# Cross attention of a two-layer decoder: full-height score products, and the same products in two 64-row strips

**Profiler page.** One profiled execution on the slowest core, in us unless ns is written; L12 is line 12 of the kernel. 1 busy time (PEld: TensorE's weight loads), 2 busy tenths in 40 slices (PEclk: granted clock), 3 DMA queues, 4 the chain that ended last, 5 costly groups with the idle time before them and its releaser, 6 DMA issues. The chain is left out here.

```text
span 3857.8 us, 114321 instructions
## 1 busy us (share of the span) xinstructions
PE 3194.4 (83%) x45355; PEld 2338.7 (61%) x45355; DVE 2560.9 (66%) x3986; ACT 2097.1 (54%) x4956; POOL 1013.5 (26%) x1240
## 2 busy tenths in 40 slices
PE   7894889998998998973338885689998998999996
PEld 5663666666666666652237774466666666666664
DVE  5654776666766776748864655667676766776773
ACT  5552566666666666662214341366665666666665
POOL 3232323322332332201100001323322332232210
PEclk9996999999999999996668786799999999999998
DMA  0004556556555555520010000666556555665642
GB/s 21 14 17 94 115 125 123 112 116 125 120 115 124 122 118 119 118 44 13 27 45 9 16 12 23 137 121 125 110 115 126 119 111 117 124 117 114 129 79 61
DMA packets 288582, 346.89 MB, mean 90 GB/s; under 512 B 138770, under 2 KB 201274, under 8 KB 287962
## 3 DMA queue, kind: packets, MB, share of 16 engines
q1 hardware_dynamic: 281530, 336.70, 42.1%
q10 hardware_dynamic: 6560, 3.28, 0.3%
HBM read 248.69 MB, written 90.73 MB: 88 GB/s over the span
## 5 line engine op out<-in xcount | busy, mean ns | idle before, releaser
L580 DVE TENSOR_REDUCE xa_max_parts<-xa_m_bank 100x2 f32<-100x964 f32 x1536 | 1732.7, 1156 | 792.1 <-PE xa_m_bank L387 789.4
L491 ACT ACTIVATE xa_probs<-xa_s_bank 128x400 f32<-128x400 f32 x3072 | 1469.0, 505 | 775.8 <-PE xa_s_bank L401 716.2
L401 PE MATMUL xa_s_bank<-xa_q_exp,xa_kop 128*128 128x200 bf16 x6144 | 941.7, 256 | 13.6 <-ACT xa_probs L491 11.6
L387 PE MATMUL xa_m_bank<-xa_kop,xa_q_max 128*100 128x482 bf16 x3072 | 916.9, 382 | 5.4 <-DVE xa_max_parts L580 4.1
L401 PEld LDWEIGHTS xa_s_bank<-xa_q_exp,xa_kop 128*128 128x128 bf16 x6144 | 508.6, 100 | 397.5 <-issue 131.5
L420 PE MATMUL xa_o_bank<-xa_probs,xa_v_op 128*9 128x100 f32 x24576 | 699.4, 256 | 0.0
L420 PEld LDWEIGHTS xa_o_bank<-xa_probs,xa_v_op 128*9 128x9 f32 x24576 | 508.2, 93 | 151.6 <-issue 105.4
L615 POOL TENSOR_TENSOR xa_rstd<-xa_var_eps,xa_expo 100x1 f32<-100x1 f32 x64 | 34.9, 545 | 1217.8 <-DVE xa_var_eps L567 1217.8
L387 PEld LDWEIGHTS xa_m_bank<-xa_kop,xa_q_max 128*100 128x100 bf16 x3072 | 334.1, 129 | 25.1 <-DVE xa_max_parts L580 16.1
L371 PE MATMUL xa_misc<-xa_wv,xa_ctx_v 96*128 96x128 f32 x1536 | 254.3, 288 | 49.2 <-DVE xa_shift L534 48.4
L371 PEld LDWEIGHTS xa_misc<-xa_wv,xa_ctx_v 96*128 96x128 f32 x1536 | 217.3, 191 | 104.0 <-DVE xa_shift L534 63.7
(11 more groups left out here) (223 smaller groups left out, 3518.9 us busy)
## 6 DMA issues: line engine op xcount, KB each, us to landing
k_scratch<-xa_kparts SPq DMA_DIRECT2D x128, 541.5 KB, 6.0
xa_kop<-k_scratch SPq DMA_DIRECT2D x512, 135.4 KB
xa_kop<-k_scratch SPq DMA_DIRECT2D x512, 90.2 KB
xa_ctx_k<-ctx_t SPq DMA_DIRECT2D x64, 541.5 KB, 6.5
xa_ctx_v<-ctx_t SPq DMA_DIRECT2D x64, 541.5 KB, 7.8
xa_kop<-k_scratch SPq DMA_DIRECT2D x512, 45.1 KB
xa_q_max<-q_scratch SPq DMA_DIRECT2D x128, 75.0 KB, 3.8
xa_q_exp<-xa_shift SPq DMA_DIRECT2D x512, 0.8 KB
```

The source lines that it names most:

```text
L387: last = pe.matmul(m_bank[u % 2][0:Q, j, 0:MW], q_max[:, par, h, :], kop[:, par, h // 2, k0:k0 + MW], start=True, stop=True)
L401: last = pe.matmul(s_bank[s % 2][:, Q * j:Q * (j + 2)], kop[:, par, h // 2, 128 * t:128 * (t + 1)], q_exp[:, par, h:h + 2, :], start=True, ...
L491: nc.scalar.activation(probs[:, s % NP, :], s_bank[s % 2][:, 0:4 * Q], ACT.Exp, scale=SCALE).then_inc(exp_done, 1)
L580: nc.vector.tensor_reduce(parts[:, 2 * u:2 * u + 2], m_bank[u % 2][0:Q, :, 0:MW], AX.X, ALU.max).then_inc(max_taken, 1)
```

**Timings so far.**

| | us |
|---|---|
| median of 3 runs | 3877.64 |
| lowest and highest | 3843.37, 3878.17 |
| profiled execution, its own time | 3859.7 |
| span of its profile | 3857.8 |
| TensorE matmuls busy | 3194.4 (83%) |
| TensorE weight loads busy | 2338.7 (61%) |
| VectorE busy | 2560.9 (66%) |
| ScalarE busy | 2097.1 (54%) |
| GpSimd busy | 1013.5 (26%) |

**Reference program.**

```python
q = (x @ Wq).reshape(B, N, HEADS, hd).transpose(0, 2, 1, 3)
k = (context @ Wk).reshape(B, M, HEADS, hd).transpose(0, 2, 1, 3)
v = (context @ Wv).reshape(B, M, HEADS, hd).transpose(0, 2, 1, 3)
scores = jnp.einsum('bhid,bhjd->bhij', q, k) * scale
scores = jnp.where(context_mask[:, None, None, :], scores, max_neg)
attn = jax.nn.softmax(scores, axis=-1)
out = jnp.einsum('bhij,bhjd->bhid', attn, v)
out = out.transpose(0, 2, 1, 3).reshape(B, N, DIM)
return out @ Wo
```

**Modification.** The query operands lose their zeros: `q_max` and `q_exp` hold 8 slots of 100 queries in place of 16, with the even head of a pair in the lower strip of 64 partitions and the odd one in the upper. Every product of scores now contracts over the 51 partitions of one strip. A score step takes four heads of one strip, with four matmuls of 100 columns and four weight loads, in place of two matmuls of 200 columns that take a pair each. The chunks go through the heads of the other strip, and TensorE's program alternates one chunk and one score step. `kop` is loaded by strip and by four pairs. Uses of `misc` that were spread over two units are made in one, always after the second of a unit pair's first two score steps or the third of the four; their units move a little. The rows of x and the context for the key projection are requested in the step before the one that reads them. The waits of the score steps and chunks each also count up a semaphore (`passed`). The output weights' rows are reordered on the host to the new order of the heads, and the template of the query operand is half as wide (not shown).

```diff
-        tmpl = sb("tmpl", [128, H])
+        tmpl = sb("tmpl", [128, HP])
         kop = sb("kop", [128, 2, HP, S2P], BF16)
-        q_max = sb("q_max", [128, 2, H, Q], BF16)
-        q_exp = sb("q_exp", [128, 2, H, Q], BF16)
+        q_max = sb("q_max", [128, 2, HP, Q], BF16)
+        q_exp = sb("q_exp", [128, 2, HP, Q], BF16)
...
-        N_KDMA = 6 + (mask_rows is not None)
+        N_KDMA = 3 + (mask_rows is not None)
...
                 u = []
+                if self.A:
+                    u += [("x_t", 0, 0, 1), ("q", 0, 1, 1)]
                 if self.C:
-                    u += [("max_rows1", 0, 1, 1)]
+                    u += [("max_rows1", 0, 2, 1)]
+                if self.D:
+                    u += [("turn_back", 0, 4, 1), ("att_t", 0, 6, 1), ("proj_o", 0, 8, 1)]
                 if self.A:
-                    u += [("x_t", 0, 2, 1)]
-                if self.D:
-                    u += [("turn_back", 0, 3, 2)]
-                if self.A:
-                    u += [("q", 0, 6, 1)]
-                if self.D:
-                    u += [("att_t", 0, 7, 1), ("proj_o", 0, 8, 1)]
-                if self.A:
-                    u += [("k", c, 10 + 2 * c, 2) for c in range(NCH)]
+                    u += [("k", c, 10 + 2 * c, 1) for c in range(NCH)]
                 if self.B:
-                    u += [("max_rows0", 0, 16, 1), ("v", 0, 17, 2), ("v", 1, 19, 2), ("v", 2, 21, 2)]
+                    u += [("max_rows0", 0, 16, 1)] + [("v", c, 18 + 2 * c, 1) for c in range(NCH)]
...
+        def strip_rows(strip):
+            return slice(64 * strip, 64 * strip + ROWS)
...
-                for strip in range(2):
-                    row = 64 * strip
-                    for parts in (3, 2, 1):
-                        rows = HD * parts
-                        sp.dma_start(kop[row:row + rows, par, 2 * g:2 * g + 2, 0:S2],
-                                     k_scratch[b, strip, 0:rows, 2 * g:2 * g + 2, :]).then_inc(kop_in[par][g], 16)
-                        row += rows
+                p0, row = 4 * (g // 2), 64 * (g % 2)
+                for parts in (3, 2, 1):
+                    rows = HD * parts
+                    sp.dma_start(kop[row:row + rows, par, p0:p0 + 4, 0:S2],
+                                 k_scratch[b, g % 2, 0:rows, p0:p0 + 4, :]).then_inc(kop_in[par][g], 16)
+                    row += rows
                 if mask_rows is not None:
-                    sp.dma_start(kop[50:115:64, par, 2 * g:2 * g + 2, 0:S2],
-                                 mask_rows[b].unsqueeze(1).to_broadcast([2, 2, S2])).then_inc(kop_in[par][g], 16)
+                    row = 64 * (g % 2) + 50
+                    sp.dma_start(kop[row:row + 1, par, p0:p0 + 4, 0:S2],
+                                 mask_rows[b].unsqueeze(1).to_broadcast([1, 4, S2])).then_inc(kop_in[par][g], 16)
...
-                        h0 = HP * half + strip
-                        sp.dma_start(q_exp[r:r + 1, par, h0:h0 + HP - 1:2, :],
-                                     shift[strip:HP:2, half, part, :]).then_inc(shift_in[half], 16)
-
-            def load_rows(st):
-
-                wait(sp, misc_taken, st.uses, passed["sp"])
+                        sp.dma_start(q_exp[r:r + 1, par, 4 * half:4 * half + 4, :],
+                                     shift[4 * (1 - strip):4 * (1 - strip) + 4, half, part, :]).then_inc(shift_in[half], 16)
+
+            def load_first(st):
+
                 if st.A:
                     sp.dma_start(x_rows[:, :], x_in[st.b(3)]).then_inc(x_rows_in, 16)
                     sp.dma_start(ctx_k[:, :], ctx_t[st.b(3)]).then_inc(ctx_k_in, 16)
+
+            def load_next(st):
+
+                if st.A:
+                    wait(sp, misc_taken, st.used("k", NCH - 1), passed["sp"])
+                load_first(Step(st.n + 1))
...
-                filling = st.b(0) < 0
-                if not filling:
-                    load_rows(st)
+                if st.n == -3:
+                    load_first(st)
+                load_rows(st)
...
-                        sp.dma_start(q_max[64 * strip:64 * strip + 48, par, strip:H:2, :],
+                        sp.dma_start(q_max[64 * strip:64 * strip + 48, par, :, :],
...
+                load_next(st)
...
-                    for g in (2 * part, 2 * part + 1):
+                    for g in range(NQ):
...
-                    n0 = KCH // 2 * part
-                    n1 = min(n0 + KCH // 2, S2 - KCH * c)
-                    last = pe.matmul(misc[:, n0:n1], wk[:, :], ctx_k[:, KCH * c + n0:KCH * c + n1], start=True, stop=True)
+                    n = min(KCH, S2 - KCH * c)
+                    last = pe.matmul(misc[:, 0:n], wk[:, :], ctx_k[:, KCH * c:KCH * c + n], start=True, stop=True)
                 elif name == "v":
                     if part == 0:
                         wait(pe, ctx_v_in, st.count(1, 16, 16))
                     if c == 0 and part == 0 and st.b(1) == 0:
                         pe.wait_ge(const_set, N_CONST)
-                    for j in (2 * part, 2 * part + 1):
+                    for j in range(4):
...
-                h, c = divmod(2 * u + j, MCH)
-                par = st.par(1)
+
+                g, x = divmod(2 * u + j, KT)
+                i, c = divmod(x, MCH)
+                par, strip, p = st.par(1), 1 - g % 2, 4 * (g // 2) + i
+                rows = strip_rows(strip)
                 if j == 0:
                     if u == 0:
-                        wait(pe, q_in[par], st.in_parity(1, 16 * N_QDMA))
+                        wait(pe, q_in[par], st.in_parity(1, 16 * N_QDMA), passed["pe"])
                     if u % PER_G == 0:
-                        wait(pe, kop_in[par][u // PER_G], st.in_parity(1, 16 * N_KDMA))
-                    wait(pe, max_taken, st.count(1, UNITS, u - 1))
+                        wait(pe, kop_in[par][2 * (g // 2) + strip], st.in_parity(1, 16 * N_KDMA), passed["pe"])
+                    wait(pe, max_taken, st.count(1, UNITS, u - 1), passed["pe"])
                 k0 = (MW - 1) * c
-                last = pe.matmul(m_bank[u % 2][0:Q, j, 0:MW], q_max[:, par, h, :], kop[:, par, h // 2, k0:k0 + MW],
+                last = pe.matmul(m_bank[u % 2][0:Q, j, 0:MW], q_max[rows, par, p, :], kop[rows, par, p, k0:k0 + MW],
                                  start=True, stop=True)
...
                 g, t = divmod(s, KT)
-                par = st.par(0)
+                par, p0, rows = st.par(0), 4 * (g // 2), strip_rows(g % 2)
                 if s in (0, STEPS // 2):
-                    wait(pe, shift_in[2 * s // STEPS], st.count(0, 64, 64))
-                wait(pe, exp_done, st.count(0, STEPS, s - 1))
-                for j in (0, 2):
-                    h = 4 * g + j
-                    last = pe.matmul(s_bank[s % 2][:, Q * j:Q * (j + 2)], kop[:, par, h // 2, 128 * t:128 * (t + 1)],
-                                     q_exp[:, par, h:h + 2, :], start=True, stop=True)
+                    wait(pe, shift_in[2 * s // STEPS], st.count(0, 64, 64), passed["pe"])
+                wait(pe, exp_done, st.count(0, STEPS, s - 1), passed["pe"])
+                for j in range(4):
+                    last = pe.matmul(s_bank[s % 2][:, Q * j:Q * (j + 1)], kop[rows, par, p0 + j, 128 * t:128 * (t + 1)],
+                                     q_exp[rows, par, p0 + j, :], start=True, stop=True)
...
-                                     v_op[:, par, t, 4 * g + j, :],
+                                     v_op[:, par, t, 2 * (4 * (g // 2) + j) + g % 2, :],
...
-                    if st.C:
-                        scores(st, 2 * u)
-                        if first:
-                            scores(st, 2 * u + 1)
-                    if st.B:
-                        max_chunk(st, u, 0)
-                        max_chunk(st, u, 1)
-                    if st.C and not first:
-                        scores(st, 2 * u + 1)
-                    for use in st.at(u):
-                        use_misc(st, *use)
+                    for j in range(2):
+                        if st.B:
+                            max_chunk(st, u, j)
+                        if st.C:
+                            scores(st, 2 * u + j)
+                        if j == first:
+                            for use in st.at(u):
+                                use_misc(st, *use)
...
+                for name, c in st.after(UNITS):
+                    take_misc(st, name, c)
...
-                    if st.C and u == 2:
+                    if st.C and u == 3:
...
```

More of the change, by code:

```diff
@@ L61, in cross_attention @@
     BLOCK = 4
+    ROWS = 51
     NP = 2 * BLOCK
@@ L271, in load_rows @@
                     sp.dma_start(ctx_k[:, :], ctx_t[st.b(3)]).then_inc(ctx_k_in, 16)
+            def load_next(st):
+                if st.A:
+                    wait(sp, misc_taken, st.used("k", NCH - 1), passed["sp"])
+                load_first(Step(st.n + 1))
+            def load_rows(st):
+                wait(sp, misc_taken, st.uses, passed["sp"])
                 if st.D:
@@ L303, in body @@
```

(16 more changed lines are left out.)

**Outcome.** New time over old: 1.033, so slower.

The changed kernel takes 3,993.3 us, the median of four runs (3,973.2 to 4,006.9), against 3,867.8 us before: a ratio of 1.033, with a 95% interval of 1.025 to 1.041. It is slower.

The account below looks back on a forecast made before the run. The prediction took TensorE to bound the cross attentions. From 3,878 us it took 260 for removed waits and 165 for overlapping strips, giving 3,453; it predicted 3,450 us, 8 times in 10 between 3,300 and 3,680.

Parts of the forecast that it names:

- The two waits, 260 us: In the two cross attentions, TensorE's waits for x rows and VectorE's shift go: 4.1 us a step, about 260 us.
- Row strips overlap, 165 us: In the cross attentions, chunks hide under score steps in the other 64-row strip: 2.6 us a step, about 165 us.
- The named way to the other side: In the cross attentions, row strips do not overlap: 5.8 us a step lost against 4.1 saved, about 3,985 us; slower 0.14.

**Why the prediction was wrong.**

The forecast was 3,450 us, by two gains; the kernel measured 3,993 us, 3.3% slower than before. The main cause is the way in which the key operand is now loaded: one strip of 64 partitions at a time. With each load bringing two head pairs into both strips, as before the change, all bytes and the same strip products, the changed kernel took 3,650 us (this time and the next two are single runs). With the same twelve transfers at the same moments, but all of one strip before the other, it took 3,875 us, so the order of the strips alone costs 225 us. With the loads cut to 64 of 1,444 columns from the third batch row on, the same TensorE program took 3,445 us. So the loads cost 548 us as the change makes them and 205 us by pairs into both strips; cut in the kernel before, they had cost 228 us.

The chain behind it: the transfers into one strip are slower (a 2,888-byte packet took 232 ns in the median against 214, and the data queue filled 67.4% of the engines' time against 57.1% for slightly fewer bytes). TensorE's instruction packets begin late among them, and 94 gaps of TensorE, 208 us in all, end 1.1 to 2.0 us after one has landed. Behind the stalls the strip program stays at half clock: 965 us in the two cross attentions, 232 before.

- **The two waits, 260 us: right for the one that was run alone.** The forecast had 217 us of it for TensorE's wait for the rows of x that the next query projection reads. With these x rows requested a step earlier, as the change does, and nothing else changed, the full-height kernel took 3,576 us, 296 us less than before. TensorE's idle time in the cross attentions fell by 176 us; the half clock that had followed the waits, for which the forecast had nothing, fell from 232 to 6 us, and at 0.63 of the work that is worth some 80 us more, an estimate. The wait for VectorE's shift was not removed by itself; with the loads cut it is gone.
- **Row strips overlap, 165 us: right in kind.** The forecast had four score steps at 1.52 us with the chunks hidden under them; four score steps and four chunks took 1.08 us together, so two units with their sums need 1.88 us of TensorE and not 2.40. How much of it reaches the time at equal loads no run shows: strips with cut loads are 131 us faster (3,445 us) than the full height with early x rows (3,576 us), which has full loads and still waits 48 us for the shift. With full loads, by pairs into both strips, the strip kernel took 3,650 us, 75 us more than that full-height kernel.
- **The step that failed: the transfers had no term.** The sum, 3,878 - 260 - 165 us, holds nothing for the operand's loads, although the change gives them another size and destination at equal bytes. The runs show 548 us in its place, 343 us of them for the new way of loading. It also holds nothing for instructions that come late. The change needs 18% more instruction packets (414 against 351), but these alone do not make them late: by pairs into both strips the same number cost 54 us in such gaps. Nor does heavy traffic alone: the full-height kernel with early x rows, at 135 GB/s and a 65.5% share, lost 7 us.
- **The clock had no term.** The stalls themselves only replaced the old waits (TensorE's idle time in the two cross attentions went from 239 to 276 us), but 733 us more were spent at half clock, and in 672 us of them TensorE did not stand. It got through 0.64 of the work there (12.3 matmuls per us in place of 19.4), so they cost some 245 us, an estimate. Against the strips with cut loads, 225 us more of idle time and, by the same estimate, some 280 us of half clock make up most of the 548 us. With x rows requested late again and hardly any load traffic, 156 us of gaps brought 751 us at half clock in the strip program; 225 us of gaps brought 232 us in the kernel before.
- **The named way to the other side came out at nearly the measured time (3,985 us) by luck:** it had the row strips not overlap. They overlap better than forecast.

The Trainium skill, "SBUF — State Buffer", Door 1: The DMA port swizzle, says that partitions 0 to 63 lie behind eight of the sixteen ports through which transfers reach the memory, and 64 to 127 behind the other eight. The runs agree in direction: with strips filled one after the other 68% of the engines' time went on 46.6 MB, with strips alternating 60% on 51.5 MB. No trace here shows a port, so that this is the reason is argued, not shown. Shown is the cost of the order.

That late instructions are the link rests on the packets' landings and on a stall between a weight load and its matmul, where the program has no wait. The instruction fetch was not varied by itself, so its own share of the 548 us, beside late shift rows (46 us of TensorE's waits in the changed kernel, 3 us with the cut loads), stays open; so does what in the strip program keeps the clock down.

**What to carry to other kernels.**

When a change halves the partitions that a transfer fills, cost the transfer anew, even at equal bytes, and try the halves in alternation: here that order alone was worth 225 us of 3,875. In an unrolled program look at TensorE's "issue" gaps beside the instruction queue's packets before and after adding matmuls; and test each part of a change alone, since here x rows requested a step earlier gave 7.6% and the rest took back more than that.

**What was not expected of the hardware.**

In the changed kernel TensorE stopped for 6 us between a weight load and its matmul, with no wait there, and restarted 1.7 us after a 16,384-byte instruction packet had landed; the longest gap that ended behind such a packet was 8.5 us. 94 of its 123 gaps over 0.3 us in the cross attentions ended 1.1 to 2.0 us after one. The Trainium skill, "Advanced Engine Details and Errata", ISA Cache, gives 16 KB, 256 instructions, as the size of an instruction cache line; the packets agree.

With score products in 51-row strips (loads cut, x rows requested late) TensorE stayed at half clock throughout 30.7 us in which its records show it busy all the time; in the full-height program before, all 51 stretches at half clock in the cross attentions lasted 3.4 or 6.8 us. With hardly any stalls the same strip program ran from 700 to 1,100 us at a granted clock of 1.00.
